# Turning a unit's softmax maxima one slot earlier in a chain of four cross-attention layers

### What does this kernel compute?

```python
scores = einsum('bhqd,bhkd->bhqk', q, k) * scale + mask
attn = softmax(scores, axis=-1)
out = einsum('bhqk,bhkd->bhqd', attn, v)
x = norm_or_residual(out @ Wo + bo, x)   # layers 1 and 3 add an MLP
```

### What does the change do?

In a slot, TensorE turns the maxima of unit n + 1 behind the weighted values of unit n - 1 and in front of the side work of the slot's second place; before, it turned them at the start of slot n + 1. ScalarE's copy to `m_rows` moves likewise, behind the copy of the weighted values. The first unit's turn and copy stand ahead of the loop. The order in which the two PSUM banks are used is the same.

```diff
--- before.py
+++ after.py
@@ -298,10 +298,10 @@
         temps = [key for key in side if key[0] in ("TX", "TC", "TO", "TL", "F", "Q", "K")]
         temp_of = {key: n for n, key in enumerate(temps)}
         att_uses = []
-        for n in range(N + 2):
-            att_uses += [("MT", n)] if n < N else []
+        for n in range(-1, N + 2):
             att_uses += [("OT", n - 2)] if n >= 2 else []
             att_uses += [("PV", n - 1)] if 1 <= n <= N else []
+            att_uses += [("MT", n + 1)] if n + 1 < N else []
         att_use_of = {key: n for n, key in enumerate(att_uses)}
         halves = [(n, f) for n in range(N) for f in range(2)]
         chunk_keys = [key for key in side if key[0] == "W"]
@@ -916,10 +916,9 @@
                     side_step(key)
                 for f in range(2):
                     scores_for_maxima(0, f)
+                turn_maxima(0)
                 pe.wait_ge(const_ready.sem, const_ready.at("select"))
                 for n in range(N + 2):
-                    if n < N:
-                        turn_maxima(n)
                     if n + 1 < N:
                         for f in range(2):
                             scores_for_maxima(n + 1, f)
@@ -931,6 +930,8 @@
                         turn_outputs(n - 2)
                     if 1 <= n <= N:
                         weighted_values(n - 1)
+                    if n + 1 < N:
+                        turn_maxima(n + 1)
                     if n < N:
                         for key in beside[n, 1]:
                             side_step(key)
@@ -1082,6 +1083,11 @@
                         with nc.allow_non_contiguous_dma(reason="a few hundred elements, once in a layer"):
                             act.dma_start(to, of).then_inc(*g.rise(n))
 
+                def keep_maxima(n):
+                    act.wait_ge(mt_full.sem, mt_full.at(n))
+                    nc.scalar.activation(m_rows[:, n % 2, :], att_bank(("MT", n))[:, 0:64].bitcast(BF16),
+                                         ACT.Copy).then_inc(*mt_out.rise(n))
+
                 load_columns(LAYERS[0])
                 act.wait_ge(const_loaded.sem, const_loaded.at("gate"))
                 nc.scalar.activation(gate[:, 1:2], gate[:, 0:1], ACT.Tanh).then_inc(*tanh_ready.rise("gate"))
@@ -1099,15 +1105,13 @@
                 load_columns(LAYERS[1])
                 load_columns(LAYERS[3])
                 act.wait_ge(*last_low(LAYERS[0], ("o",)))
+                keep_maxima(0)
                 for n in range(N + 1):
                     if n == first_unit[11]:
                         act.wait_ge(v_bias_stored.sem, v_bias_stored.at("v"))
                         act.wait_ge(mlp_bias_added.sem, mlp_bias_added.at(GROUPS - 1))
                         load_columns(LAYERS[2])
                     if n < N:
-                        act.wait_ge(mt_full.sem, mt_full.at(n))
-                        nc.scalar.activation(m_rows[:, n % 2, :], att_bank(("MT", n))[:, 0:64].bitcast(BF16),
-                                             ACT.Copy).then_inc(*mt_out.rise(n))
                         for key in beside[n, 0]:
                             side_step(key)
                         for f in range(2):
@@ -1124,6 +1128,8 @@
                         width = layer_of(units[n - 1][0]).unit * 32
                         nc.scalar.activation(o_t[:, (n - 1) % 2, 0:width], att_bank(("PV", n - 1))[:, 0:width],
                                              ACT.Copy).then_inc(*pv_out.rise(n - 1))
+                    if n + 1 < N:
+                        keep_maxima(n + 1)
                     if n < N:
                         for key in beside[n, 1]:
                             side_step(key)
```

### What does the profiler show before the change?

How to read it: one execution, slowest core, us unless ns; L and a number is a source line. 1 busy time by engine, 2 the same in 40 slices (tenths; PEclk the granted TensorE clock), 3 DMA queues, 4 the chain that set the end, 5 groups by cost and what they waited for, 6 DMA issues and landing times.

```text
span 1328.8 us, 30648 instructions
## 1 busy us (share of the span) xinstructions
PE 1047.9 (79%) x11808; PEld 884.9 (67%) x11808; DVE 789.8 (59%) x2974; ACT 563.0 (42%) x1291; POOL 420.5 (32%) x379
## 2 busy tenths in 40 slices
PE   2366877877789886887888866888988888889886
PEld 1355766766767765665666655677877777778775
DVE  3655555455456655556557654666566666556763
ACT  2043544344443533433334443445445545544542
POOL 1134434343322313213213322333323333442420
PEclk9578989999899988988889988899999999999997
DMA  3587234523343141452253366516525441446871
GB/s 99 114 177 176 65 85 111 128 76 90 68 74 65 49 98 49 77 102 62 47 107 91 85 148 132 120 53 144 130 70 133 97 93 45 105 92 143 188 154 40
DMA packets 117550, 132.29 MB, mean 100 GB/s; under 512 B 15760, under 2 KB 103840, under 8 KB 111648
## 3 DMA queue, kind: packets, MB, share of 16 engines
q1 hardware_dynamic: 81424, 97.90, 33.0%
q10 hardware_dynamic: 35984, 32.44, 10.7%
HBM read 91.76 MB, written 38.54 MB: 98 GB/s over the span
## 4 chain that ended last, share of the span: by engine, by line
PE 57%; DVE 15%; ACT 10%; issue 6%; DMA 6%; ACTq 3%; POOL 3%; SPq 1%; DVEq 0%; POOLq 0%
PE ps_s L704 27%; PE ps_b L880 6%; PE ps_d L901 6%; PE ps_b L883 5%; PE ps_b L875 4%; PE ps_a L853 3%; DMA c_lo<-ct 3%; PE ps_s L718 3%; ACT parts L1013 3%; DVE m_neg L1341 2%; PE ps_d L911 2%; DVE t L1235 2%; ACT t L1029 2%; ACT t L960 2%; ACT L1034 2%
## 5 line engine op out<-in xcount | busy, mean ns | idle before, releaser
L1115 ACT ACTIVATE probs<-ps_b 128x512 f32<-128x512 f32 x384 | 216.7, 597 | 258.3 <-PE ps_b L883 257.4
L880 PE MATMUL ps_b<-stacks 97*128 97x128 bf16 x1536 | 223.6, 231 | 45.9 <-ACT m_rows L1109 45.8
L883 PE MATMUL ps_b<-m_rows,select 128*128 128x128 bf16 x1536 | 221.7, 230 | 0.0
L880 PEld LDWEIGHTS ps_b<-stacks 97*128 97x128 bf16 x1536 | 153.0, 103 | 99.4 <-ACT m_rows L1109 57.1
L1341 DVE TENSOR_REDUCE m_neg<-ps_a 128x4 f32<-128x512 f32 (+1 forms) x256 | 164.2, 683 | 43.6 <-PE ps_a L853 43.6
L1470 POOL TENSOR_TENSOR parts<-t,parts 128x512 bf16<-128x512 f32 x72 | 81.7, 1134 | 296.8 <-DVE parts L1245 296.8
L883 PEld LDWEIGHTS ps_b<-m_rows,select 128*128 128x128 bf16 x1536 | 159.2, 104 | 0.2
L901 PE MATMUL ps_d<-probs,values 128*32 128x128 f32 x3072 | 131.3, 292 | 0.0
L853 PE MATMUL ps_a<-stacks 97*128 97x128 bf16 (+1 forms) x1280 | 119.6, 233 | 5.1 <-DMA stacks<-key_bias 4.5
L1322 DVE CUSTOM_DVE_ANT_0 c_tok<-ps_a,mask_tok 128x128 bf16<-128x128 f32 x512 | 112.6, 285 | 0.0
L1109 ACT ACTIVATE m_rows<-ps_d 128x128 bf16<-128x128 bf16 x192 | 53.0, 276 | 131.9 <-PE ps_d L862 105.3
(11 more groups left out here) (176 smaller groups left out, 2734.7 us busy)
## 6 DMA issues: line engine op xcount, KB each, us to landing
q_parts<-parts SPq DMA_DIRECT2D x32, 384.0 KB, 2.8
k_parts<-parts SPq DMA_DIRECT2D x32, 384.0 KB, 2.8
stacks<-q_parts SPq DMA_DIRECT2D x32, 384.0 KB
stacks<-k_parts SPq DMA_DIRECT2D x96, 128.0 KB
stacks<-k_parts SPq DMA_DIRECT2D x32, 384.0 KB
stacks<-q_parts SPq DMA_DIRECT2D x32, 256.0 KB
x_in<-x_after ACTq DMA_DIRECT2D x24, 256.0 KB, 8.7
x_tok<-x_after ACTq DMA_DIRECT2D x24, 256.0 KB, 5.8
```

The costliest lines, as they stand in the source:

```text
L880: nc.tensor.matmul(to, k_stack(i)[0:ROWS, k, (h0 + u) // layer.group, cut], q_stack(i)[0:ROWS, h0 + u, cut], start=not layer.float_mask, s ...
L883: last = nc.tensor.matmul(to, select[:, u, :], m_rows[:, n % 2, :], start=False, stop=True, skip_group_check=layer.float_mask)
L1115: nc.scalar.activation(probs[:, (2 * n + f) % 4, :], ps_b[f][:], ACT.Exp).then_inc(*b_out.rise((n, f)))
```

### How fast was the old version?

| what | value |
| --- | --- |
| time, median of 3 runs | 1323.05 us (1320.27 to 1333.71) |
| the profiled execution: its time, its span | 1330.59 us, 1328.8 us |
| TensorE matmuls (PE) busy | 1047.9 us, 79% of the span |
| VectorE (DVE) busy | 789.8 us, 59% |
| ScalarE (ACT) busy | 563.0 us, 42% |
| GpSimd (POOL) busy | 420.5 us, 32% |
| chain that ended last, by engine | PE 57%, DVE 15%, ACT 10%, issue 6%, DMA 6% |

### Did it help?

The edit cost 5.1% of the run time.

The change made the kernel slower: 1393.40 us (median of 4 runs, 1383.24 to 1403.31) against 1325.34 us (median of 4), a ratio of 1.0507 with a 95% interval of 1.0411 to 1.0602. The prediction was 1295 us and faster. The profiled execution took 1391.80 us, its span is 1390.0 us, 61.2 us more than the span before.

The account below looks back on a forecast made before the run. It took TensorE to be bound by latency in slots with a filled second place. A gain of some 52 us less 24 us of new waits left 28 us net, so 1295 us, range 1274 to 1322 us.

Parts of the forecast that it names:

- all 70.9 us: Slots with second-place side work: next scores wait for ScalarE's side work, 45.8 us, and then its maxima copy, 25.1 us.
- 73% of the 70.9 us, 52 us: Gain claimed from copying the maxima ahead of side work; the exponentials still queue behind that side work.
- a sum for one slot: Example slot: scores start near 437.6, exponentials end about 440.8, weighted values otherwise at 442.24; about 1.45 us gained of 2.
- 30 new waits of 0.8 us, 24 us: Price of the early turn: TensorE waits for VectorE's division to free the bank, today 40.6 us in 50 turns.
- some 125 of the 192 slots: Slots with a filled second place by the program's plan; the change was claimed to act only there.
- The way that it named for a slower result: VectorE late in 100 filled slots, 80 us of new waits against 52, giving 1351 us; slower by over 1%: chance 0.10.
- its first side work in the same slot: VectorE was said to divide behind its own first side work, so the turn waits for the bank, 0.8 us each.

### Why was the prediction wrong?

The main cause of the slowdown: TensorE is held in front of a slot's side work until VectorE has divided the outputs of the unit that is two before the slot's own, since the turned maxima go into the PSUM bank that this division reads. These waits rose from 40.6 to 180.5 us. With the wait alone put into the kernel before, and nothing moved, it took 1406.1 us against 1326.2; with the changed order kept and the turn given another bank it took 1313.8 us instead of 1393.4. (The turn is TensorE's transpose of a unit's maxima. A slot is one step of the pipeline over the units. It is called filled when TensorE has side work in its second place, in front of which the turn now stands.)

- The prediction counted all 70.9 us in which the second scores wait for the copied maxima as waits behind side work, and had the early copy end most of them. Most did go: 11.8 us were left. But by the timeline only 54.5 of the 70.9 us stood behind a filled slot; the other 16.4 us were elsewhere.
- It kept 73% of the 70.9 us, 52 us, as a gain, from a sum for one slot that left 1.45 us of a wait of about 2. This step failed. The sum stopped at the weighted values of that slot. TensorE then came sooner to its next turn and waited 1.74 us there for VectorE, so that 0.75 us was left where the sum had 1.45. Over the whole kernel, against the kernel before with the wait alone, the early turn and copy are worth some 13 us, and the intervals of the two runs do not keep that clear of zero.
- It priced the turn's wait for the division at 30 new waits of 0.8 us, 24 us. This is the step that turned the sign. TensorE waited in 89 more of the filled slots, at 1.43 us a wait, and the wait alone, put into the kernel before, costs 80 us. The prediction took the size from the 50 such waits in the trace of before, and these were no sample of it: 41 of them fell in slots that are not filled. In the filled slots the turn stood behind side work that hid VectorE's lateness, and the change took away just that cover.
- It took some 125 of the 192 slots to have work in their second place. The program's plan has 118, and 109 of them are filled with work of TensorE.
- The way that it named for a slower result, VectorE late in 100 slots, is what happened: 98 filled slots waited. It priced this at 80 us and kept the gain of 52 us, so that its 1351 us was still too low.
- It had VectorE divide late because of its first side work in the same slot. That holds only in part. In the first layer 17 filled slots have an empty first place, and all 17 waited, 32.1 us together. There the side work of the slot before and the reduction of the maxima stand ahead of the division: in one of them the outputs were turned by about 200.3 us, and the division began at 202.61. The Trainium skill, in "PSUM — Partial Sum Buffer", section "Engine vs sequencer instructions", says that VectorE's queue is strictly first in, first out. The trace agrees: the division started 2.3 us after its input was there, right behind the maxima.

The cost is one of overlap, not of work, since every engine executes the same instructions. With the turn one side step further back the waits for the division in filled slots fell to 36.2 us and the kernel took 1307.2 us, 1.3% less than before. In the 47 slots with two or more side steps, where the turn is then still earlier than before, these waits fell from 87.1 to 28.5 us: one side step on TensorE covers about two thirds of them. The wait has two parts. Held in front of side work for the maxima alone, TensorE loses 20 us; held for the division as well, 80 us. Part of that difference goes with a lower mean clock of TensorE, 0.903 to 0.915 of full speed against 0.919 to 0.932.

The Trainium skill, in "PSUM — Partial Sum Buffer", section "PSUM bank collisions raise a hardware error", says to guard PSUM by bank and quadrant and not by address. By it the free columns of the divided bank would not have helped; no run here shows it.

A rival is TensorE's clock, which was lower after the change: 0.906 to 0.925 of full speed as the mean of a run, against 0.915 to 0.932 before. It explains only a small part. At the same mean clock of 0.925 the one run after the change took 1383.24 us, and two runs before took 1323.94 and 1325.85 us, so that at least 57 us of the 68 remain. In the profiled executions the busy time of the same matmuls rose by 11.6 us, at a mean clock of 0.917 against 0.922. Whether the waits bring the lower clock about stays open.

### What carries over to other kernels?

The waits of a profile show only what nothing hides. Before an instruction is moved ahead of other work, read in the trace when each thing that it waits for is done (its input, and the last reader of the buffer that it writes), and compare this with the time at which the instruction would now be reached. The waits at its old place do not tell it: here they were 8.2 us in the slots where the move made them 140.6 us. A producer that is moved forward for one consumer should keep independent work in front of it, as long as the slowest of the things it waits for is late, or get a buffer whose last reader is early.

### What was not expected of the hardware?

The busy time of the same 11808 matmuls is not a constant of the kernel: over the six profiled executions it ran from 1039.0 us, at a mean granted clock of 0.935 of full speed, to 1067.7 us at 0.915. Up to 28.7 us of a difference between two of these spans thus lies in the matmuls and not in waits; the waits were therefore also compared by themselves here. The runs of one kernel show it too: those of the changed kernel took from 1383.24 us at a clock of 0.925 to 1403.31 us at 0.906.
